# A decoder layer on one core: the last layer norm moved into eight in-place buffers

## The edit

All eight groups get a buffer of their own in the arena's upper part, where the expert weights were, and the norm is written in place. SyncE issues all eight loads without waiting in between, and ScalarE's norms wait for no store. VectorE works out mean and variance with one aggregate instruction per tile and one addition of epsilon, in place of seven small instructions per group. GpSimd norms the fourth tile of each group and ScalarE the other three; the store waits for both. Some semaphores of the routing stage are shared between signals (the waits there stay on the same events).

```diff
-        sum3 = next_low("end", 4, QT, E)
-        out_rows = next_low("end", 2, QT, E)
-        stats3 = next_low("end", 2, QT, 6)
-        mean3 = next_low("end", 4, QT)
-        rstd3 = next_low("end", 4, QT)
+        sum3 = carve(big, 0, GROUPS3, QT, E)
+        stats3 = next_low("end", GROUPS3, QT, 6)
+        norm3_of = next_low("end", GROUPS3, QT, 2)
+        mean3, rstd3 = norm3_of[:, :, :, 0], norm3_of[:, :, :, 1]
+        bias3 = next_low("end", GROUPS3, QT)
...
-            def load_sums(g, v):
-                if g >= 4:
-                    sp.wait_ge(out_ready, QT * (g - 3))
-                sp.dma_start(sum3[:, v], sum_group[g].rearrange("(p t) e -> p t e", p=P)).then_inc(y_loaded[v], 16)
             sp.wait_ge(y_added, 16 * LOTS)
-            for g in range(TILES // QT):
-                load_sums(g, g % 4)
+            for g in range(GROUPS3):
+                sp.dma_start(sum3[:, g], sum_group[g].rearrange("(p t) e -> p t e", p=P)).then_inc(y_loaded[g], 16)
...
-            def norm3(g, u, v):
-                if g >= 2:
-                    act.wait_ge(out_stored[u], 16 * (g // 2))
+            def norm3(g):
                 act.wait_ge(shift3_made, g + 1)
-                for t in range(QT):
-                    nc.scalar.activation(out_rows[:, u, t, :], sum3[:, v, t, :], ACT.Identity, bias=mean3[:, v, t:t + 1],
-                                         scale=rstd3[:, v, t:t + 1]).then_inc(out_ready, 1)
-                act.wait_ge(out_ready, QT * (g + 1))
-                act.dma_start(out_group[g].rearrange("(p t) e -> p t e", p=P),
-                              out_rows[:, u]).then_inc(out_stored[u], 16)
+                for t in range(QT - 1):
+                    nc.scalar.activation(sum3[:, g, t, :], sum3[:, g, t, :], ACT.Identity, bias=bias3[:, g, t:t + 1],
+                                         scale=rstd3[:, g, t:t + 1]).then_inc(out_ready, 1)
+                act.wait_ge(out_ready, (QT - 1) * (g + 1))
+                act.wait_ge(last_ready, g + 1)
+                act.dma_start(out_group[g].rearrange("(p t) e -> p t e", p=P), sum3[:, g]).then_inc(out_stored, 16)
...
-            for g in range(TILES // QT):
-                root(rstd3[:, g % 4, :], QT, B + g + 1)
+            for g in range(GROUPS3):
+                root(rstd3[:, g, :], QT, B + g + 1)
+                pool.wait_ge(rstd_ready, B + g + 1)
+                t = QT - 1
+                nc.gpsimd.tensor_scalar(sum3[:, g, t, :], sum3[:, g, t, :], mean3[:, g, t:t + 1], rstd3[:, g, t:t + 1],
+                                        ALU.subtract, ALU.mult).then_inc(last_ready, 1)
...
-                dve.wait_ge(stats3_done, QT * (g + 1))
-                if g >= 4:
-                    dve.wait_ge(out_ready, QT * (g - 3))
-                moments(stats3[:, u], mean3[:, v, :], rstd3[:, v, :], g)
+                    shift3(g - 1)
+                dve.wait_ge(stats3_done, QT * (g + 1)).then_inc(dve_waited, 1)
+                for t in range(QT):
+                    nc.vector.bn_aggr(norm3_of[:, g, t, :], stats3[:, g, t, :]).then_inc(moments3_made, 1)
+                dve.wait_ge(moments3_made, QT * (g + 1))
+                nc.vector.tensor_scalar(rstd3[:, g, :], rstd3[:, g, :], EPS, None, ALU.add).then_inc(var_made, 1)
```

More of the change, by code:

```diff
@@ L45 @@
 TILES = T // P
+GROUPS3 = TILES // QT
 MASKED = 1e10
@@ L328, in decoder_layer @@
         count_psum = psum[:, 4, 0:P]
-        count_beside = sem("count_beside")
+        count_and_gap = sem("count_and_gap")
         weights_loaded = sem("weights_loaded")
@@ L378, in decoder_layer @@
         res_kept = sem("res_kept")
-        moment_step = sem("moment_step")
-        mean_added = sem("mean_added")
         var_made = sem("var_made")
@@ L402, in decoder_layer @@
         stats3_done = sem("stats3_done")
+        moments3_made = sem("moments3_made")
         slot_hits = sem("slot_hits")
@@ L433, in decoder_layer @@
         w_low_made = sem("w_low_made")
-        gap_made = sem("gap_made")
-        gap_exp = sem("gap_exp")
+        gap_and_picks = sem("gap_and_picks")
         gates_made = sem("gates_made")
-        picked_made = sem("picked_made")
-        counted = sem("counted")
+        routing_products = sem("routing_products")
         scan_step = sem("scan_step")
@@ L445, in decoder_layer @@
         slots_marked = sem("slots_marked")
-        table_done = sem("table_done")
         slot_step = sem("slot_step")
@@ L459, in decoder_layer @@
         y_beside = sem("y_beside")
-        gates_turned = sem("gates_turned")
         gates_copied = sem("gates_copied")
@@ L464, in decoder_layer @@
         out_ready = sem("out_ready")
+        last_ready = sem("last_ready")
         shift3_made = sem("shift3_made")
@@ L467, in decoder_layer @@
         ctx_loaded = [sem("ctx_loaded0"), sem("ctx_loaded1")]
-        out_stored = [sem("out_stored0"), sem("out_stored1")]
+        out_stored = sem("out_stored")
         rows_loaded = [sem("rows_loaded0"), sem("rows_loaded1"), sem("rows_loaded2"), sem("rows_loaded3")]
         x2_stored = [sem("x2_stored0"), sem("x2_stored1")]
-        y_loaded = [sem(f"y_loaded{v}") for v in range(4)]
+        y_loaded = [sem(f"y_loaded{g}") for g in range(GROUPS3)]
         y_added = sem("y_added")
@@ L574, in _ @@
                          gates_t[0:TOP * TILES, :]).then_inc(f_tables_stored, 16)
-            def load_sums(g, v):
-                if g >= 4:
-                    sp.wait_ge(out_ready, QT * (g - 3))
-                sp.dma_start(sum3[:, v], sum_group[g].rearrange("(p t) e -> p t e", p=P)).then_inc(y_loaded[v], 16)
             sp.wait_ge(y_added, 16 * LOTS)
-            for g in range(TILES // QT):
-                load_sums(g, g % 4)
-            for u in (0, 1):
-                sp.wait_ge(out_stored[u], 16 * (TILES // QT // 2))
+            for g in range(GROUPS3):
+                sp.dma_start(sum3[:, g], sum_group[g].rearrange("(p t) e -> p t e", p=P)).then_inc(y_loaded[g], 16)
+            sp.wait_ge(out_stored, 16 * GROUPS3)
         @block.tensor
@@ L723, in _ @@
             route(B - 1)
-            pe.wait_ge(picked_made, 1)
+            pe.wait_ge(gap_and_picks, 2)
             nc.tensor.matmul(psum[:, 0, 0:TILES * N_EXP], consts[:, AT_BELOW:AT_BELOW + P],
@@ L729, in _ @@
             nc.tensor.matmul(psum[:, 1, 0:TILES * N_EXP], ones_pp[:, :],
-                             picked.rearrange("p t n -> p (t n)"), start=True, stop=True).then_inc(counted, 1)
+                             picked.rearrange("p t n -> p (t n)"), start=True, stop=True).then_inc(routing_products, 1)
             for j in range(TOP * TILES):
@@ L737, in _ @@
                                         start=(j == 0), stop=(j == TOP * TILES - 1))
-            last.then_inc(table_done, 1)
+            last.then_inc(routing_products, 1)
             pe.wait_ge(gates_made, 4)
-            nc.tensor.transpose(psum[0:TOP * TILES, 3, 0:P], top_v.rearrange("p k t -> p (k t)"), ident).then_inc(gates_turned, 1)
+            nc.tensor.transpose(psum[0:TOP * TILES, 3, 0:P], top_v.rearrange("p k t -> p (k t)"), ident).then_inc(routing_products, 1)
             pe.wait_ge(routed, 1)
@@ L1045, in _ @@
             high_parts(N_EXP - 1, 1)
-            nc.scalar.activation(count_psum, consts[:, AT_COUNT:AT_COUNT + P], ACT.Copy).then_inc(count_beside, 1)
-            act.wait_ge(gap_made, 1)
-            nc.scalar.activation(top_v[:, 1, :], top_v[:, 1, :], ACT.Exp).then_inc(gap_exp, 1)
+            nc.scalar.activation(count_psum, consts[:, AT_COUNT:AT_COUNT + P], ACT.Copy).then_inc(count_and_gap, 1)
+            act.wait_ge(gap_and_picks, 1)
+            nc.scalar.activation(top_v[:, 1, :], top_v[:, 1, :], ACT.Exp).then_inc(count_and_gap, 1)
             def lot(s, v, i):
@@ L1081, in _ @@
                                      ACT.Copy, scale=consts[:, AT_ROW:AT_ROW + 1]).then_inc(slots_marked, 1)
-            act.wait_ge(gates_turned, 1)
+            act.wait_ge(routing_products, 3)
             nc.scalar.activation(gates_t[0:TOP * TILES, :], psum[0:TOP * TILES, 3, 0:P], ACT.Copy).then_inc(gates_copied, 1)
@@ L1091, in _ @@
             result_beside(LOTS - 1, 2, LOTS // 4)
-            def norm3(g, u, v):
-                if g >= 2:
-                    act.wait_ge(out_stored[u], 16 * (g // 2))
+            def norm3(g):
                 act.wait_ge(shift3_made, g + 1)
-                for t in range(QT):
-                    nc.scalar.activation(out_rows[:, u, t, :], sum3[:, v, t, :], ACT.Identity, bias=mean3[:, v, t:t + 1],
-                                         scale=rstd3[:, v, t:t + 1]).then_inc(out_ready, 1)
-                act.wait_ge(out_ready, QT * (g + 1))
-                act.dma_start(out_group[g].rearrange("(p t) e -> p t e", p=P),
-                              out_rows[:, u]).then_inc(out_stored[u], 16)
-            for g in range(TILES // QT):
-                norm3(g, g % 2, g % 4)
+                for t in range(QT - 1):
[5 more added lines that the diff above has]
```

(37 more changed lines are left out.)

## The computation

```python
def _layernorm(x, axis=-1, eps=1e-05):
    m = jnp.mean(x, axis=axis, keepdims=True)
    v = jnp.var(x, axis=axis, keepdims=True)
    return (x - m) / jnp.sqrt(v + eps)

x = _layernorm(x + attn(x))            # window attention, 16 heads
x = _layernorm(x + cross(x, ctx))      # masked attention on ctx
x = _layernorm(x + experts(x))         # 8 experts, the best 2 of each row
```

## The kernel as it stood

| what | value |
|---|---|
| median of three runs | 1171.63 us (1171.17 to 1171.71) |
| the profiled execution, time and span | 1173.19 us, span 1170.8 us |
| end stage: first load issued, end of the span | 1135.40 us, 1170.8 us |
| ScalarE: four norms of one group (L1098) | 2.07 us |
| VectorE: from the shift of one group to the next, first groups (L1754) | 1142.48, 1144.94, 1147.39 us |
| GpSimd's power in the end stage alone (L1195) | 8 of 1011 ns |
| ScalarE issues the last store (L1101) | 1167.36 us, for 0.35 us |

### Its profile

One profiled execution on the slowest core, in us unless ns is written; L12 is line 12 of the kernel. 1 busy time (PEld: TensorE's weight loads), 2 busy tenths in 40 slices (PEclk: granted clock), 3 DMA queues, 4 the chain that ended last, 5 costly groups with the idle time before them and its releaser, 6 DMA issues.

```text
span 1170.8 us, 24977 instructions
## 1 busy us (share of the span) xinstructions
PE 952.9 (81%) x8069; PEld 768.7 (66%) x8070; DVE 821.6 (70%) x1260; ACT 461.5 (39%) x1068; POOL 711.4 (61%) x461
## 2 busy tenths in 40 slices
PE   7994089998998989858888349999999999999940
PEld 4542088888988988746666237777777777777730
DVE  4899999999999998238888774444444444444435
ACT  3676224434444544425656322222222222222215
POOL 3575599999999999300001055666666766666522
PEclk9998589999999999979999669999999999999985
DMA  3272011121122112476684401222222222222236
GB/s 103 72 120 50 30 41 62 52 67 51 61 67 67 59 53 67 163 260 220 215 276 170 166 24 39 47 40 45 45 45 45 41 46 43 45 45 41 33 84 226
DMA packets 69914, 100.23 MB, mean 86 GB/s; under 512 B 9248, under 2 KB 51680, under 8 KB 68928
## 3 DMA queue, kind: packets, MB, share of 16 engines
q1 hardware_dynamic: 52816, 76.86, 21.2%
q0 software_dynamic: 15904, 18.66, 10.0%
q10 hardware_dynamic: 1152, 4.19, 0.9%
HBM read 73.83 MB, written 26.25 MB: 85 GB/s over the span
## 4 chain that ended last, share of the span: by engine, by line
PE 44%; DVE 28%; issue 15%; DMA 5%; ACT 3%; POOL 3%; DVEq 1%; SPq 0%; ACTq 0%; POOLq 0%
PE psum L760 16%; DVE mid L1408 11%; PE psum L768 10%; PE psum L770 5%; PE psum L619 3%; DVE psum L1415 2%; DMA sum_dram<-arena,mid 2%; PE psum L599 2%; PE psum L662 2%; PE psum L752 2%; DVE arena L1562 1%; ACT arena L1098 1%; PE psum L711 1%; PE psum L602 1%; DMA out<-arena 1%
## 5 line engine op out<-in xcount | busy, mean ns | idle before, releaser
L619 PE MATMUL psum<-consts,mid 128*128 128x128 f32 x2176 | 256.5, 280 | 58.0 <-POOL mid L1171 58.0
L619 PEld LDWEIGHTS psum<-consts,mid 128*128 128x128 f32 x2176 | 253.4, 196 | 64.9 <-issue 48.2
L760 PE MATMUL psum<-arena 128*128 128x128 f16 x3408 | 286.9, 220 | 4.1 <-issue 3.8
L760 PEld LDWEIGHTS psum<-arena 128*128 x3408 | 239.8, 98 | 74.7 <-issue 8.8
L1171 POOL TENSOR_TENSOR mid<-arena 128x2304 f32<-128x2304 f32 (+1 forms) x62 | 251.1, 4072 | 9.9 <-POOL arena L1162 6.7
L768 PE MATMUL psum<-arena 128*128 x568 | 215.1, 380 | 4.9 <-DVE arena L1719 1.2
L1249 POOL DMA_INDIRECT sum_dram<-arena,mid x71 | 141.3, 1991 | 43.4 <-issue 20.5
L1728 DVE SCALAR_TENSOR_TENSOR arena<-psum,arena 128x256 f32<-128x256 f32 x71 | 34.3, 484 | 186.0 <-ACT arena L1068 131.6
L770 PE MATMUL psum<-arena 128*128 x568 | 154.8, 273 | 0.0
L1068 ACT ACTIVATE arena<-psum,arena 128x256 f32<-128x256 f32 x71 | 33.6, 473 | 296.3 <-PE psum L770 296.3
L1408 DVE TENSOR_TENSOR mid<-psum,arena 128x4352 f32<-128x4352 f32 x32 | 149.8, 4683 | 0.6 <-issue 0.4
(11 more groups left out here) (196 smaller groups left out, 1436.0 us busy)
## 6 DMA issues: line engine op xcount, KB each, us to landing
arena<-w_t SPq DMA_DIRECT2D x64, 256.0 KB, 2.8
arena<-w_t SPq DMA_DIRECT2D x16, 1024.0 KB, 10.8
arena<-x SPq DMA_DIRECT2D x32, 128.0 KB, 2.1
arena<-x_dram SPq DMA_DIRECT2D x8, 512.0 KB, 5.2
arena<-ctx_t SPq DMA_DIRECT2D x8, 512.0 KB, 6.1
arena<-ctx SPq DMA_DIRECT2D x8, 512.0 KB, 6.7
x_dram<-mid SPq DMA_DIRECT2D x8, 512.0 KB, 3.3
arena<-sum_dram SPq DMA_DIRECT2D x8, 512.0 KB, 4.9
```

The costliest lines, as they stand in the source:

```text
L619: last = nc.tensor.matmul(psum[:, u, c * P:(c + 1) * P], products[half][:, w, c * P:(c + 1) * P], ident, start=(a + w == 0 and c == 0), st ...
L760: last = nc.tensor.matmul(dst, block_of(w, e, 0, c * F + j * P, P), x[:, u, c * P:(c + 1) * P], start=(k == 0 and c == 0), stop=(k == 2 an ...
```

## A guess before measuring

Once buffer waits go, the slowest of three engines bounds the end stage at about 2.15 us per group: last store 1158.9 us, plus 3.4 us is 1162.3; with another microsecond for close transfer limits, 1163.8 us predicted, range 1161.5 to 1166.5.

## Measured

Change in run time: -0.33%.

The changed kernel takes 1167.51 us (median of 12 runs, 1165.83 to 1169.64); the kernel before, run beside it 12 times, 1171.40 us. The ratio is 0.9967 with a 95% interval of 0.9957 to 0.9977: faster beyond doubt, by 3.9 us, where 7.8 us were forecast and the range ended at 1166.5 us.

The account below looks back on a forecast made before the run.

Parts of the forecast that it names:

- norms waiting for stores, and loads waiting for norms: End stage: ScalarE's norms wait for output buffers, 5.60 us in one case, and loads for input buffers; the change removes both.
- the last store at 23.5 us after the first load: End stage: first store at 1143.8 us, seven further groups bring the last store to 1158.9 us; first load issued at 1135.40.
- the 3.4 us: End of the kernel: time from the last store to the end, taken over from the kernel before, giving 1162.3 us.
- The pace: End stage, per group: VectorE 2.1 us, ScalarE 2.05 us, GpSimd 2.15 us; the slowest sets about 2.15 us.
- The 1.37 us: GpSimd's power per group in the end stage, priced from the cross stage as (19.1 - 8.1)/8, for the same tile layout.
- The 0.73 us: GpSimd's norm of one tile per group in the end stage, priced from an elementwise product of the same size.
- the microsecond allowed for transfers: End stage: another microsecond added because the engine limit and the transfer limit lie so close.
- The transfers as a second limit: End stage: transfers need 23.6 us together, with some 2 us of start, so cannot end before 1161 us.
- The strongest case against: End stage: GpSimd's two-operation norm takes 2.4 us, its 3.8 us per group holds back stores: 1174 us; slower given 0.03.

## Review

### Why the prediction came out wrong: the end did not hang on the last store

**What the change removed (right).** The forecast said that norms waiting for stores, and loads waiting for norms, bound the end stage (from the first load's issue to the end of the span), and that eight buffers dissolve this. They do: with the buffers alone, and mean, variance and norms as before, the stage went from 35.4 to 31.4 us, all of the measured gain. In the chain of waits of the changed kernel no store stands any more.

**The main cause of the missing half (the step that failed).** The forecast put the last store at 23.5 us after the first load and added the 3.4 us that had lain between the last store's issue and the end of the kernel before, as if the end followed the last store. The end hung on GpSimd instead. Each engine closes the program with an instruction called DRAIN, and the program's closing barrier waits for all of them; GpSimd's ends 6.95 us behind its last other instruction. In the kernel before, two ends happened to lie together: the stores were in at 1170.2 us, and GpSimd's drain of 8.0 us ended at 1170.6 us. The changed kernel issued its last store 7.19 us earlier in the stage and had its stores in at 1161.5 us, but GpSimd's last instruction ended only 3.95 us earlier in the stage, at 1158.2 us, and its drain at 1165.1 us. So 6.7 us lie between the last store's issue and the end, and the gain is the 3.95 us by which GpSimd came earlier. That it is GpSimd and not the stores was shown in both directions: a memset of 1.81 us added behind its last norm, with no store touched, lengthened the stage by 1.81 us; its last norm given to VectorE, with the last store issued at the same point, shortened it by 1.35 us, which is how much earlier GpSimd finished.

**The pace (too short by 0.2 us a group).** The forecast took 1.37 us for GpSimd's power (the variance raised to minus one half) and 0.73 us for its norm, and called the sum, 2.10 us, 2.15 us a group; measured were 1.03 and 1.23 us, and 2.33 us a group. Both terms were mis-sized. The 1.37 us came from the mean of eight powers in the cross stage and was put down to the tile's layout. But of these eight five took 1.01 us and three 1.99 us, all in the same layout, and that layout took 1.03 us here. Why three were slow no run shows. All 16 powers of the kernel before, eight in the cross stage and eight in the end stage:

```profile
L1195 POOL TENSOR_TENSOR arena<-arena,minus_half x16: 1006/1007/1989, 526.5 to 1162.6; 128x4 f32<-128x4 f32 x16
```

The 0.73 us was that of a product of two tiles of the same size; a subtraction and a product with one scalar per row each took 1.23 us. Over seven groups the pace moved the last store from 23.5 to 24.8 us.

**The sum.** An estimate of the stage without GpSimd's drain is 24.8 us to the last store's issue and 3.0 us behind it, as measured with all norms on ScalarE, where the stores do set the end: 27.8 us. The forecast's gain of 7.8 us implied 35.4 - 7.8 = 27.6 us. So without the drain the forecast would have come close, but in part by luck: 1.3 us too little for the pace, set off against 0.4 us too much behind the last store and 0.7 us left of the microsecond allowed for transfers. The drain adds 31.4 - 27.8 = 3.6 us.

**The transfers as a second limit (not met).** The forecast added a microsecond because transfers and engines were close to binding together. The transfers kept the DMA engines busy for 21.6 us instead of 23.6. The loads, all issued at once, took a median of 7.4 us to land where it had been 4.9, but VectorE waited for the first of them alone; and the stores were in 2.8 us behind the last one's issue, as in the kernel before (2.9 us).

**The strongest case against (partly right).** The forecast named GpSimd's norm as the way to lose, by its pace, at 2.4 us instead of 0.73, and 3.8 us a group. At 1.23 us the pace was 2.33 us a group, and the kernel became faster. But the norms did cost, by GpSimd's closing drain: with all norms back on ScalarE and the rest of the change kept, the last store went out 1.6 us later and the stage was still 29.45 instead of 31.43 us (the time 1165.52 us, 1167.51 us for the whole change). The aggregates, on the other hand, helped: with them that kernel's stage is 1.9 us shorter than the 31.39 us of the buffers alone, since GpSimd's last power starts 20.0 instead of 23.2 us after the first load's issue. The two parts cancelled.

The Trainium skill, "GPSIMD Engine Reference", section 4.1 (Engine selection), says that GpSimd is about twice as slow as VectorE on elementwise work with two inputs and roughly at line rate with one. The trace disagrees for this form: the norm, one tile in with two operations, took 1.23 us on GpSimd and 0.41 us on VectorE, three times as long, and the measurement decides.

The Trainium skill, "Perfetto Trace Analysis", section "GPSIMD Engine Instruction", advises timing GpSimd by the spacing of starts instead of by spans. Here the two nearly agree, as the next power starts 1.19 to 1.22 us behind the start of a norm whose span is 1.23 us.

### What to carry to other kernels

A kernel's end need not hang on its last store: before pricing a change there, list the closing drains of all engines beside the last store's landing, and move whatever sets the later one. Where GpSimd's drain is the later one, as here, work given to GpSimd at the end is paid in full, even if it relieves a busier engine: one norm of 1.23 us on GpSimd in the last group cost 1.35 us, while VectorE did it in 0.41 us and the last store went out at the same point. And a gap that is read from the kernel before can hide two ends that coincide: a change that brings forward one of them more than the other leaves the other to set the end.

### What the runs showed that was not expected

GpSimd's drain ends 6.93 to 6.95 us behind its last other instruction in six kernels, be that a power, a norm or a memset, while in the changed kernel ScalarE's drain took 0.15 us, VectorE's 0.20 us and TensorE's 1.9 us. What it does in that time no run shows. It isn't a wait for the last of GpSimd's own additions to memory: SyncE issues the first load only once these have landed, over 20 us before GpSimd's last instruction ends in each kernel. Whether it would be as long in a program in which GpSimd had issued no indirect DMA was not tried.

The views don't name this wait by itself. The chain stops at the last instruction that does work, at 1158.64 us of 1165.3, and the view of waits of SyncE's queue in the changed kernel puts the closing wait down to the wrong engine:

```profile
SPq L134 <- DMA out<-arena: 22.7, 1, 22.7
SPq L134 <- PEq L134: 3.8, 1, 3.8
```

TensorE's drain had begun at 1124.2 us and taken 1.9 us; from 1161.5 us on, for 3.8 us, the drain still running was GpSimd's, up to 1165.1 us.
